# Four score banks, one side bank, and dense products in one run of twelve

**Profile.** One profiled execution on the slowest core, in us unless ns is written; L12 is line 12 of the kernel. 1 busy time (PEld: TensorE's weight loads), 2 busy tenths in 40 slices (PEclk: granted clock), 3 DMA queues, 4 the chain that ended last, 5 costly groups with the idle time before them and its releaser, 6 DMA issues.

```text
span 2536.1 us, 43160 instructions
## 1 busy us (share of the span) xinstructions
PE 2406.8 (95%) x13984; PEld 1629.8 (64%) x13984; DVE 1754.9 (69%) x4221; ACT 1212.6 (48%) x3463; POOL 843.4 (33%) x1251
## 2 busy tenths in 40 slices
PE   5889999999999999987899999999999999999996
PEld 3556666666666666654666666566666666788885
DVE  5677888887787778879377877868787877312222
ACT  2355444544444544445356657675666656211111
POOL 2333344444444434432144444443333434000000
PEclk9899999999999999998999999999999998999998
DMA  9234221222232212222222122322212242701101
GB/s 346 95 109 110 101 75 68 93 76 101 84 109 84 101 63 73 80 92 79 100 97 101 51 81 93 117 68 80 101 41 91 70 172 81 278 34 71 38 17 38
DMA packets 101613, 238.34 MB, mean 94 GB/s; under 512 B 19688, under 2 KB 23784, under 8 KB 96784
## 3 DMA queue, kind: packets, MB, share of 16 engines
q1 hardware_dynamic: 101392, 235.60, 26.2%
HBM read 155.28 MB, written 80.30 MB: 93 GB/s over the span
## 4 chain that ended last, share of the span: by engine, by line
PE 71%; DVE 17%; issue 5%; DMA 3%; ACT 2%; POOL 1%; SPq 0%; DVEq 0%; ACTq 0%; POOLq 0%
PE bank L1655 32%; PE bank L233 13%; PE bank L249 8%; PE bank L272 8%; PE bank L665 5%; DVE lay_lut_w L648 4%; PE bank L237 3%; DVE lay_nmax L287 3%; DVE lay_pt L319 2%; DMA h_work<-lay_hh 2%; DVE lay_eq L631 1%; ACT lay_w L334 1%; PE bank L477 1%; PE bank L1704 1%; DVE lay_x L385 1%
## 5 line engine op out<-in xcount | busy, mean ns | idle before, releaser
L347 POOL TENSOR_SCALAR lay_w<-lay_w,lay_rs 128x128 f32<-128x128 f32 (+3 forms) x1024 | 680.9, 674 | 1235.5 <-DVE lay_rs L300 1235.2
L334 ACT ACTIVATE lay_w<-bank,lay_nmax 128x128 f32<-128x128 f32 (+3 forms) x1024 | 542.7, 530 | 802.2 <-DVE lay_nmax L287 782.4
L287 DVE TENSOR_REDUCE lay_nmax<-bank 128x1 f32<-128x128 f32 (+3 forms) x1024 | 493.2, 483 | 296.4 <-PE bank L237 292.5
L249 PE MATMUL bank<-all_ident,lay_w 128*128 128x128 f32 x2560 | 458.9, 279 | 24.1 <-DVE lay_pt L319 11.3
L648 DVE SCALAR_TENSOR_TENSOR lay_lut_w<-lay_eq,lay_lut,lay_lut_w 128x528 f32<-128x528 bf16 x480 | 406.7, 847 | 1.7
L249 PEld LDWEIGHTS bank<-all_ident,lay_w 128*128 128x128 f32 x2560 | 305.3, 143 | 76.5 <-issue 35.0
L317 ACT ACTIVATE lay_pt<-bank 128x128 f32<-128x128 f32 (+3 forms) x768 | 320.9, 418 | 64.9 <-PE bank L249 64.7
L233 PE MATMUL bank<-lay_kt,lay_qt 64*128 64x128 f32 (+3 forms) x1024 | 261.1, 491 | 22.9 <-ACT lay_w L334 21.8
L233 PE MATMUL bank<-lay_m_kt,lay_m_qt 32*128 32x256 f32 (+3 forms) x1024 | 252.0, 483 | 11.1 <-ACT lay_w L334 10.2
L1655 PE MATMUL bank<-lay_f_h,lay_f_w 128*128 128x512 f32 (+1 forms) x1056 | 256.0, 395 | 0.0
L1655 PEld LDWEIGHTS bank<-lay_f_h,lay_f_w 128*128 128x128 f32 (+1 forms) x1056 | 196.0, 187 | 43.6 <-issue 0.6
(11 more groups left out here) (157 smaller groups left out, 2998.0 us busy)
## 6 DMA issues: line engine op xcount, KB each, us to landing
h_work<-lay_hh SPq DMA_DIRECT2D x60, 512.0 KB, 3.0
lay_h<-h_work SPq DMA_DIRECT2D x15, 2048.0 KB, 8.0
x_work<-lay_x SPq DMA_DIRECT2D x24, 1024.0 KB, 4.7
lay_x<-x_work SPq DMA_DIRECT2D x24, 1024.0 KB, 5.9
w_work<-lay_lut_w SPq DMA_DIRECT2D x32, 528.0 KB, 3.1
lay_f_w<-w_work SPq DMA_DIRECT2D x11, 1536.0 KB, 11.8
lay_m_h<-h_work SPq DMA_DIRECT2D x8, 2048.0 KB, 8.0
lay_lut_w<-in_idx_dram SPq DMA_DIRECT2D x32, 264.0 KB, 2.8
```

The costliest lines, as they stand in the source:

```text
L249: mm = pe.transpose(self.bank[self.TURNED[u % len(self.TURNED)]][:, to * P:(to + 1) * P], self.w[:, u % self.WR, m * P:(m + 1) * P], self. ...
L287: dve.tensor_reduce(self.nmax[:, u % self.SMALL:u % self.SMALL + 1], self.scores(u)[:, 0:n * P], AX, ALU.max, negate=True).then_inc(self.s ...
L334: act.activation(self.w[:, u % self.WR, 0:n * P], self.scores(u)[:, 0:n * P], ACT.Exp, bias=self.nmax[:, k:k + 1], accum_out=self.sums[:, ...
L347: pool.tensor_scalar(w, w, self.rs[:, k:k + 1], 1.0, ALU.mult, ALU.mult).then_inc(self.s_norm, 1)
```

**Timings so far.**

| | before |
|---|---|
| time, median of 3 | 2535.94 us |
| profiled execution's own time | 2538.1 us |
| its span | 2536.1 us |
| PE busy (matmuls) | 2406.8 us, 95% |
| DVE busy | 1754.9 us, 69% |
| ACT busy | 1212.6 us, 48% |
| POOL busy | 843.4 us, 33% |
| stretch 1350 to 1550 us, in the 16-head stream: PE, DVE busy | 100%, 76% |
| TensorE's granted clock there | 1.00 of full |

**Task.**

```python
def _L1_attn_ref(x, Wq, Wk, Wv, Wo):           # layer 0's second block has the same form
    q = (x @ Wq).reshape(b, n, h, d).transpose(0, 2, 1, 3)      # h = 16, d = 32
    k = (x @ Wk).reshape(b, n, h, d).transpose(0, 2, 1, 3)
    v = (x @ Wv).reshape(b, n, h, d).transpose(0, 2, 1, 3)
    logits = jnp.einsum('bhqd,bhkd->bhqk', q, k) * scale
    mask = jnp.triu(jnp.ones((n, n), dtype=bool), 1)
    logits = jnp.where(mask, logits, mask_value)
    attn = jax.nn.softmax(logits, axis=-1)
    out = jnp.einsum('bhqk,bhkd->bhqd', attn, v)
    return out.transpose(0, 2, 1, 3).reshape(b, n, dim) @ Wo
```

**Change tried.** In the 16-head units the scores go round four banks (0, 1, 2, 7) in place of three, and the dense jobs use bank 6 alone once the stream of these heads has begun. A score product then waits for the exponential of the unit four before it. The twelve products of a job stand in its third and fourth step, six each, in place of three in each of its four steps; since the third ends with them and the fourth begins with them, they are one run. A job starts when the job before it has been copied out of bank 6. The first products of the MLP, which are done early in the last batch, use bank 6 alone as well and their steps are spread a little.

```diff
--- before.py
+++ after.py
@@ -108,13 +108,13 @@
 
 
 
-    SCORES = (0, 1, 2)
+    SCORES, MORE = (0, 1, 2), (0, 1, 2, 7)
     TURNED = (3, 4)
     VALUES = 5
     SIDE = (6, 7)
     SMALL = 8
     PAIR = 5 * S
-    new_slot = None
+    new_slot = new_bank = None
 
     def __init__(self, c, bank, segments, gap, lag, pt, w, consts):
         self.LAG, self.WR, self.GAP = lag, w.shape[1], gap
@@ -186,7 +186,21 @@
         return (0, i + 1) if self.lower(u) else (i, TT - i)
 
     def scores(self, u):
-        return self.bank[self.SCORES[u % len(self.SCORES)]]
+        if u < self.first:
+            return self.bank[self.SCORES[u % len(self.SCORES)]]
+        return self.bank[self.MORE[(u - self.first) % len(self.MORE)]]
+
+    def scores_free(self, pe, u):
+
+        n = u - self.first
+        if n < 0 and u >= len(self.SCORES):
+            pe.wait_ge(self.s_exp, u - len(self.SCORES) + 1)
+        elif n >= len(self.MORE):
+            pe.wait_ge(self.s_exp, u - len(self.MORE) + 1)
+        elif n >= 0:
+            pe.wait_ge(self.s_exp, self.first)
+        if n == len(self.SCORES):
+            self.new_bank(pe)
 
     def by_act(self, u):
 
@@ -227,9 +241,7 @@
             h = self.unit(v)[0]
             n_in, hd = self.head_of[h][0:2]
             rows = slice(n_in * hd, (n_in + 1) * hd)
-            if v >= len(self.SCORES):
-
-                pe.wait_ge(self.s_exp, v - len(self.SCORES) + 1)
+            self.scores_free(pe, v)
             pe.matmul(self.scores(v)[:, 0:n * P], q(h)[rows, i * P:(i + 1) * P], k(h)[rows, k0 * P:(k0 + n) * P],
                       start=True, stop=False)
         diag = i - k0
@@ -800,7 +812,17 @@
     s_pc = [c.sem(f"piece{n}") for n in range(3 * KT)]
     s_mm, s_mpart, s_pev, s_c0 = c.sem("mod_mm"), c.sem("mod_part"), c.sem("part_out"), c.sem("cols0")
     s_used, s_mcopy, s_mod, s_mout = c.sem("piece_used"), c.sem("mod_copied"), c.sem("mod_rows"), c.sem("mod_out")
+    def side_bank(it, j):
+
+        return bank[fl.SIDE[j % 2 if it < 0 else 0]]
+
     s_mh, s_pj, s_ev, s_vs = c.sem("m_h"), c.sem("pj"), c.sem("pj_out"), c.sem("vsum")
+
+    def last_bank(eng):
+
+        eng.wait_ge(s_ev, GAP)
+
+    fl.new_bank = last_bank
 
     pieces = [(raw_q[:, k, :], wq[:, :, k, :]) for k in range(KT)]
     pieces += [(raw_kv[:, k:k + 2, :], wkv[:, :, k:k + 2, :]) for k in range(0, KT, 2)]
@@ -894,7 +916,7 @@
 
     END = HEADS + NB * MSTEPS
     steps = range(-STEPS, END + XN_AT + TT)
-    F_EARLY_AT, F_RAW_AT = [25 + 2 * n for n in range(4 * KT)], (32, 40, 48, 56)
+    F_EARLY_AT, F_RAW_AT = [25 + 2 * n + n // KT * 2 for n in range(4 * KT)], (32, 42, 52, 62)
     F_GU_AT, F_SILU_AT, F_ACT_AT, F_HI_AT, F_LO_AT = (0, 8), (1, 2, 10, 17), (9, 10, 11, 18), (11, 12), (12, 13)
     F_PRE, F_FILL, F_LAG, F_ACTS = 2, 4, 6, 4
     LAST_R, LAST_Q = ITS + NB - 1, B + NB - 1
@@ -1228,7 +1250,7 @@
                 if b is None or kind == "o":
                     return
                 act.wait_ge(s_pj, projected(b, kind, n))
-                src = bank[fl.SIDE[j % 2]]
+                src = side_bank(it, j)
                 if kind == "q":
                     act.activation(m_qt[:, n, :], src[:, :], ACT.Copy, scale=MD ** -0.5).then_inc(s_ev, 1)
                 elif kind == "k":
@@ -1249,7 +1271,7 @@
                 if n == 0:
 
                     act.wait_ge(fl.s_pv, (ITS + NB - 1) * KT)
-                act.activation(f_raw[0:r, c, m, :], bank[fl.SIDE[m]][0:r, :], ACT.Copy).then_inc(s_raw, 1)
+                act.activation(f_raw[0:r, c, m, :], bank[fl.SIDE[0]][0:r, :], ACT.Copy).then_inc(s_raw, 1)
 
             def silu(c):
                 r = size(c % NC_)
@@ -1486,7 +1508,7 @@
                 if it is not None:
                     n, z = divmod(s - GATE_AT, PARTS)
                     if 0 <= n < TT and z == 0:
-                        res.dve_gate(dve, ITS - 1 + it, n, bank[fl.SIDE[n % 2]])
+                        res.dve_gate(dve, ITS - 1 + it, n, side_bank(it, n))
                 u = fl.unit_at(step)
                 if u is not None:
                     fl.dve_max(dve, u)
@@ -1709,7 +1731,10 @@
             def heads_free(it, j):
 
                 while it >= -1:
-                    it, j = (it, j - 2) if j >= 2 else (it - 1, j - 2 + len(JOBS))
+                    if it < 0 or it == j == 0:
+                        it, j = (it, j - 2) if j >= 2 else (it - 1, j - 2 + len(JOBS))
+                    else:
+                        it, j = (it, j - 1) if j else (it - 1, len(JOBS) - 1)
                     kind, n = JOBS[j]
                     b = batch(it, kind, n)
                     if b is not None and kind == "o":
@@ -1726,12 +1751,12 @@
                 b = batch(it, kind, n)
                 if b is None:
                     return
-                out = bank[fl.SIDE[j % 2]][:, :]
+                out = side_bank(it, j)[:, :]
                 if k == 0:
                     heads_free(it, j)
-                    if it == NB and kind == "o" and n < 2:
-
-                        pe.wait_ge(s_raw, 2 * F_PRE - 1 + n)
+                    if it == NB and kind == "o" and n == 0:
+
+                        pe.wait_ge(s_raw, 2 * F_PRE)
                     if (kind, n) == ("q", 0):
                         pe.wait_ge(s_mh, 16 * (b + 1))
                     if b == 0 and n == 0:
@@ -1759,13 +1784,13 @@
                     if c == 0:
                         pe.wait_ge(s_fh[0], 16)
                     pe.wait_ge(s_fw[c], 16)
-                if k == 0 and c == 0:
-
-                    pe.wait_ge(res.s_tmp, TT * (LAST_R - 1) + TT - 1 + m)
+                if p == 0 and c == 0:
+
+                    pe.wait_ge(res.s_tmp, TT * LAST_R)
                 elif k == 0:
-                    pe.wait_ge(s_raw, 2 * c - 1 + m)
+                    pe.wait_ge(s_raw, 2 * c + m)
                 c0 = m * D + k * P
-                mm = dense(bank[fl.SIDE[m]][0:r, :], lambda z: f_w[c][:, z, c0:c0 + r], lambda z: f_h[0][:, z, k, :], k)
+                mm = dense(bank[fl.SIDE[0]][0:r, :], lambda z: f_w[c][:, z, c0:c0 + r], lambda z: f_h[0][:, z, k, :], k)
                 if k == KT - 1:
                     mm.then_inc(s_u if m else s_g, 1)
 
@@ -1783,7 +1808,7 @@
 
                             pe.wait_ge(s_act, c - 1)
                         else:
-                            pe.wait_ge(fl.s_exp, fl.total - (2 if c == F_PRE else 0))
+                            pe.wait_ge(fl.s_exp, fl.total - (2 if c == F_PRE else 3))
                     if p == KT and c < F_FILL:
                         if c == F_PRE:
                             pe.wait_ge(fl.s_exp, fl.total - 1)
@@ -1903,7 +1928,9 @@
                     for k in range(KT):
                         heads_side(-1, AHEAD + gap_at(step), k)
                 if it is not None:
-                    heads_side(it, s // PARTS, s % PARTS)
+                    z = s % PARTS - PARTS // 2
+                    for k in (range(2 * z, 2 * z + 2) if z >= 0 else ()):
+                        heads_side(it, s // PARTS, k)
                     if it == NB - 1 and s in F_EARLY_AT:
                         early(*divmod(F_EARLY_AT.index(s), 2 * KT))
                     for c in range(F_PRE, F_FILL):
```

**Effect.** The edit cost 1.4% of the run time.

The changed kernel takes 2575.41 us (median of 4 runs, 2572.34 to 2577.54) against 2537.38 us for the kernel before, measured beside it: a ratio of 1.0145, with a 95% interval of 1.0125 to 1.0164. It is 38 us slower.

A forecast was written before the change was run, and what follows sets the result against it. The prediction took TensorE to bound the 16-head stream, with a wait for score banks hidden in its busy time. It summed 2536 - 50 (bank wait) + 25 (transposes after short rounds) = 2511 us, range 2486 to 2540 us.

The forecast's parts named there:

- TensorE as the pace setter: In the 16-head stream, about 1265 to 2110 us, TensorE sets the pace, 97% to 100% busy from 1350 to 2050 us.
- a wait for score banks: Score products wait 49.8 us over the kernel for one of three banks; a fourth would save up to 50 us.
- One side bank suffices: For the dense products: a job starts about 7 us after the last and is copied out the step after its end.
- The give-back at the transposes after a short round: Transposes at a short round's end wait for normalised weights, 0.3 to 0.4 us in half of 128 jobs, 20 to 25 us.
- the two times that were set against each other: After a short round: about 2 us from maximum to normalised weights, against 1.8 us for two transposes and the next scores.
- The strongest other way: VectorE falls behind in every short round, 0.5 us or more a job, 64 us, kernel 2550 us; chance of slower 0.14.

The follow-up runs named there:

- the small table: Table products of the 16-head stream computed on 16 of 528 columns, in the changed kernel (2513.41 us) and in the kernel before (2488.42 us).

**Why the prediction was wrong.**

The main cause of the 38 us is that all twelve dense products of a job stand in one of its two rounds (a round is two steps of the stream, with the scores, transposes and V products of a pair of heads), so that the other round is too short for the engines that help TensorE. With the products alone moved, on the old three score and two side banks, the kernel took 2598.37 us against 2536.91 for the kernel before, 61 us more. With three products in the first round and nine in the second, in place of six and six, it took 2552.48 us, 17 us more. In both the score products wait longer behind the short round: there they took 112 us before, 136 us with three and nine, 177 us with none and twelve, while the ones behind the long round fell from 126 to 110 and 98 us. The four score banks with one side bank give 23 us of the 61 back, and 38 remain.

- What bounds the kernel: the prediction took TensorE as the pace setter, with a wait for score banks hidden in its busy time, worth up to 50 us. That was right. TensorE's time for the score products of the stream fell from 245 to 189 us, by 56.
- One side bank suffices: right for the run of twelve, where no product waited long for it (the dense products rose by 6 us, from 320 to 326). It was said too lightly, though: with the products spread as before, three a step, the one bank made the kernel 2623.39 us, with the dense products at 437 us.
- The give-back at the transposes after a short round was expected at 20 to 25 us, from 0.3 to 0.4 us in half of the 128 jobs. This is the term that failed. The mechanism was seen, the size was not: the transposes' time rose from 149 to 228 us, by 78 us, and dense products and products with V by 12 us more. Of 126 first transposes of a long round, 74 took over 0.25 us more than they do unhindered, 0.74 us on the mean: 58 of them waited last for normalised weights, 40 us together, and 16 for the copy that frees their bank, 14 us. Copies also held the second transposes of short rounds, 18 us, which the sum had not at all.
- Why the size was off: the two times that were set against each other were about right. In the 58 rounds held by weights, these were normalised 2.1 us on the mean after the short round's scores were done, and TensorE was ready for them after 1.7 us; the prediction had about 2 and 1.8. But the rounds scatter. VectorE works in a fixed order, and in 13 of the 58 rounds it began the maximum over 1 us after the scores were done; these 13 make 22 of the 40 us. In one of them it began 1.64 us late, behind a copy, a table term and a gate product. In the kernel before the chain is as long (2.2 us), but TensorE comes to its transposes only after 3.6 us, and 4 of them were held, by 2 us together. The copies weren't looked at.
- The strongest other way named was VectorE falling behind in the short rounds, at 0.5 us a job, 64 us, and 2550 us in total. That is near to what happened, at a higher price. But the table work that it blamed is a part only: with most of it left out, the changed kernel took 2513.41 us and the kernel before 2488.42, so 25 us of loss remain. With the reciprocal moved ahead of the maximum the changed kernel took 2566.95 us, 8 us less, near its scatter: the transposes waited less for GpSimd and more for the copies.
- The clock was left out of the sum. TensorE spent 22 us of the stream at 1.2 GHz instead of 2.4 before, and 55 us after. As work done in that time takes twice as long, an estimate from these is up to (55 - 22) / 2 = 16 us, which is contained in the shares above. It adds to the loss and isn't its cause: three and nine cost 17 us with 22 us at 1.2 GHz, as before, and with the small table the change costs 25 us with 7 us at 1.2 GHz against 12. In the trace, the clock was full through a wait of 1.73 us at a transpose and 0.51 in the 3.5 us behind it, and the twelve products there took 4.22 us, other runs of twelve 2.98 and 3.00. The Trainium skill, "TensorE: Matmul & The Clock Gate", section "HAM oscillation — how this bites in real kernels", describes how waits for transfers between bursts of matmuls bring the engine back to half rate; the trace agrees as far as half rate followed a wait, here one for GpSimd.

What stays open: what four score banks would be worth in even rounds with two side banks. That needs nine PSUM banks as the kernel is laid out, and was not tried. Nor was a kernel that keeps all twelve products in one round but not in one piece; that the short round costs and not the run itself is read from where the waits stand.

**What to carry to other kernels.**

Helper engines have to keep up with each round, not with the average: a chain of some 2.1 us over VectorE and GpSimd passes unseen in rounds of 3.5 us and stops TensorE when rounds are about 2 and 5 us, even though the mean is the same. So keep filler work even over the rounds of a software pipeline. When a change takes away one wait (here 56 us for banks), price the next wait from all the rounds of the trace and not from one: two means of 2.1 and 1.7 us hide rounds in which the helper is over 1 us late. Look also for the second wait on the same engine, here the copies. Before testing an order of work, write out what the engine gets: two steps that meet at their ends may already hold the group that the test was to make. When a cut of some engine's load speeds up the changed kernel, make the same cut in the kernel before: here it took 62 us off one and 49 off the other.

**What was not expected of the hardware.**

- GpSimd's normalisation of the attention weights took 715 ns on the mean from 1300 to 2000 us in the changed kernel, and 585 ns with VectorE's table products cut to 16 of 528 columns, though GpSimd's own work was the same. The Trainium skill, "SBUF — State Buffer", section "Who interferes with whom", says that some forms of VectorE instructions and GpSimd hold one pair of SBUF ports by turns; the two means agree with that, but no run here tells which VectorE instruction does it.
- Twelve dense products in a row took 2.98 and 3.00 us, two groups of six before the change 2 x 1.63 = 3.26 us. This little gain of a longer run is not seen in the stream's total for dense products (320 us before, 326 after), where waits and the clock outweigh it.

The rows behind the first point (busy, mean ns, idle before), without and with the cut:

```profile
L359 POOL TENSOR_SCALAR lay_w<-lay_w,lay_rs 128x256 f32<-128x256 f32 (+3 forms) x384 | 270.3, 715 | 425.8 <-DVE lay_rs L312 425.6
```

```profile
L359 POOL TENSOR_SCALAR lay_w<-lay_w,lay_rs 128x512 f32<-128x512 f32 (+3 forms) x408 | 233.3, 585 | 455.5 <-DVE lay_rs L312 455.4
```
